# Expert rows fetched by indirect DMAs, and part of the experts' output added by DMAs into DRAM tables

### What is the reference?

```python
k = int(CAPACITY_FACTOR * N / E)                       # 1024 / 8 = 128 rows for each expert
route_prob = jax.nn.softmax(xf @ Ws + bs, axis=-1).T
route_vals, routes = jax.lax.top_k(route_prob, k)
xin = xf[routes]
h = jax.nn.gelu(jnp.einsum('ekd,edf->ekf', xin, W1) + b1[:, None, :])
out = jnp.einsum('ekf,efd->ekd', h, W2) + b2[:, None, :]
out = out * route_vals[..., None]
final = jnp.zeros((N, D), dtype=x.dtype).at[routes.reshape(-1)].add(out.reshape(-1, D))
```

### What was edited?

The layer-normed rows are stored to a DRAM table z_rows, and each expert's 128 rows are fetched from it by an indirect DMA on GpSimd's queue. Their row numbers come from matmuls of S with two new columns of prp (partition number and 128 times tile number). TensorE transposes the fetched rows. Of the eight experts' y, the first five (DE = 5) are added by indirect DMAs with addition to two DRAM tables, one that begins as x and one that begins as zeros, alternately; both tables are loaded back afterwards. The last three are split and scattered by TensorE as before, with S transposed for these only. S is now built expert by expert instead of tile by tile. The low parts of the gate and up weights are computed by VectorE in 16 pieces. The sum with the experts' output has two additions for each batch, and TensorE's filler matmuls (keep_clock) have new places and numbers.

```diff
+            def fetch(e):
+
+                pool.wait_ge(idx_ready, e + 1)
+                if e == 0:
+                    pool.wait_ge(z_stored, 16)
+                if e >= 4:
+                    pool.wait_ge(xg_in[e % 4], 16 * (e // 4))
+                g.indirect_dma_start(xg[:, e, :], None, z_rows, bass.IndirectOffsetOnAxis(ap=idx[:, e:e + 1], axis=0))\
+                 .then_inc(xg_in[e % 4], 16)
+
+            def add_rows(e):
+
+                pool.wait_ge(y2_ready, e + 1)
+                if e == 0:
+                    pool.wait_ge(x_stored, 16)
+                elif e == 1:
+                    pool.wait_ge(s_zeroed, 16)
+                else:
+                    pool.wait_ge(added[e % 2], 16 * (e // 2))
+                g.indirect_dma_start(s_rows if e % 2 else x_rows, bass.IndirectOffsetOnAxis(ap=idx[:, e:e + 1], axis=0),
+                                     y2s[:, e, :], None, compute_op=ALU.add).then_inc(added[e % 2], 16)
+
+            for e in range(E0):
+                fetch(e)
+            for e in range(DE):
+                add_rows(e)
...
+            rows = lambda a: a.rearrange("(t p) d -> p t d", p=P)
+            sp.wait_ge(zero_ready, 1)
+            sp.dma_start(rows(s_rows), zero[:].unsqueeze(1).broadcast_to([P, T, P])).then_inc(s_zeroed, 16)
...
+            sp.wait_ge(x1_ready, T)
+            sp.dma_start(rows(x_rows), xs[:]).then_inc(x_stored, 16)
+            sp.wait_ge(zn_ready, T)
+            sp.dma_start(rows(z_rows), z[:]).then_inc(z_stored, 16)
+            sp.wait_ge(x_stored, 16)
+            for w, (table, tile, back) in ((1, (s_rows, xb, [s_back] * B)), (0, (x_rows, xs, x_back))):
+                sp.wait_ge(added[w], 16 * ((DE + 1 - w) // 2))
+                for b in range(B):
+                    r = slice(TB * b, TB * b + TB)
+                    sp.dma_start(tile[:, r, :], rows(table)[:, r, :]).then_inc(back[b], 16)
...
-            def st_turn(t):
-                if t >= 2:
-                    pe.wait_ge(ST_ready, t - 1)
-                for e in range(E0):
-                    ins = tr(bank16(3 + t % 2)[:, P * e:P * e + P], S[:, t, e, :], ident16[:])
+            def slots_rows(e):
+
+                if e >= 2:
+                    pe.wait_ge(idx_ready, e - 1)
+                for t in range(T):
+                    if t % TB == 0:
+                        pe.wait_ge(S_ready, 2 * e + t // TB + 1)
+                    ins = mm(bank(2 + e % 2, 8 * (e // 2), 5), S[:, t, e, :], prp[:, t, e, :], start=(t == 0 and e < 2),
+                             stop=(t == T - 1), skip_group_check=True)
+                ins.then_inc(idx_done, 1)
+
+            def st_turn(e):
+
+                pe.wait_ge(pv_sum, 2)
+                if e > DE:
+                    pe.wait_ge(ST_ready, e - DE)
+                for t in range(T):
+                    ins = tr(bank16(3)[:, P * t:P * t + P], S[:, t, e, :], ident16[:])
                 ins.then_inc(st_done, 1)
 
-            for t in range(T):
-                for half in range(2):
-                    pe.wait_ge(S_ready, 2 * t + half + 1)
-                    for part in range(3):
-                        ins = mm(bank(half), zp[:, part, t, :],
-                                 S[:, t, 4 * half:4 * half + 4, :].rearrange("p e s -> p (e s)"),
-                                 start=(t == 0 and part == 0), stop=(t == T - 1 and part == 2))
-                for e in range(E0):
-                    ins = mm(bank(2, 3 * e, 3), S[:, t, e, :], prp[:, t, e, :], start=(t == 0 and e == 0),
-                             stop=(t == T - 1), skip_group_check=True)
-                if t == T - 1:
-                    ins.then_inc(gather_done, 1)
-                if t < T - 2:
-                    st_turn(t)
-            for t in range(T - 2, T):
-                st_turn(t)
+            def turn_rows(e):
+
+                pe.wait_ge(xg_in[e % 4], 16 * (e // 4 + 1))
+                if e >= 2:
+                    pe.wait_ge(xin_ready, e - 1)
+                tr(bank(4 * (e % 2), 0, P), xg[:, e, :], ident[:]).then_inc(xt_done, 1)
 
             def expert_h(e):
                 if e == 0:
                     pe.wait_ge(ld["w1"], 16)
                     pe.wait_ge(l1m_ready, 1)
-                pe.wait_ge(xin_ready, e // 4 + 1)
+                pe.wait_ge(xin_ready, e + 1)
                 if e >= 2:
                     pe.wait_ge(hg_ready, e - 1)
                 for f in range(FC):
@@ -1109,41 +1162,53 @@
                     pe.wait_ge(ld["w2"], 16)
                 pe.wait_ge(hg_ready, e + 1)
                 if e >= 2:
-                    pe.wait_ge(yp_ready, e - 1)
+                    pe.wait_ge(y_taken, e - 1)
                 for f in range(FC):
-                    ins = mm(bank(7 * (e % 2), 128, P), hg[:, e % 2, f, :], w2s[:, e, f, :], start=(f == 0), stop=(f == FC - 1))
+                    ins = mm(bank(7 if e % 2 == 0 else 1, 128, P), hg[:, e % 2, f, :], w2s[:, e, f, :], start=(f == 0),
+                             stop=(f == FC - 1))
                 ins.then_inc(y_done, 1)
 
-            def scatter(e):
-
-                pe.wait_ge(yp_ready, e + 1)
-                if e == 0:
-                    pe.wait_ge(ST_ready, T)
+            def scatter(b, e):
+
+                pe.wait_ge(yp_ready, e - DE + 1)
                 for t in range(TB):
                     for part in range(3):
-                        ins = mm(bank(3, P * t, P), ST[:, t, e, :], yp[:, e, part, :],
-                                 start=(e == 0 and part == 0 and t == 0), stop=(e == E0 - 1), skip_group_check=True)
+                        ins = mm(bank(3 + b, P * t, P), ST[:, e - DE, TB * b + t, :], yp[:, e - DE, part, :],
+                                 start=(e == DE and part == 0 and t == 0), stop=(e == E0 - 1), skip_group_check=True)
                 if e == E0 - 1:
                     ins.then_inc(sc_done, 1)
 
-            def scatter_late(t, e0, e1):
-
-                for e in range(e0, e1):
-                    for part in range(3):
-                        ins = mm(bank(4, P * (t - TB), P), ST[:, t, e, :], yp[:, e, part, :],
-                                 start=(e == 0 and part == 0 and t == TB), stop=(e == E0 - 1), skip_group_check=True)
-                if t == T - 1 and e1 == E0:
-                    ins.then_inc(sc_done, 1)
-
+            slots_rows(0)
+            keep_clock(KEEP["rows"], 6)
+            slots_rows(1)
+            keep_clock(KEEP["rows"], 6)
+            slots_rows(2)
+            keep_clock(KEEP["fetch"], 6)
+            turn_rows(0)
+            slots_rows(3)
             expert_h(0)
+            turn_rows(1)
+            slots_rows(4)
             for e in range(E0):
                 if e + 1 < E0:
                     expert_h(e + 1)
+                if e + 2 < E0:
+                    turn_rows(e + 2)
+                if e == 0:
+                    slots_rows(5)
                 expert_y(e)
-                if e > 0:
-                    scatter(e - 1)
-            scatter_late(TB, 0, 6)
-            scatter(E0 - 1)
+                if e < 2:
+                    slots_rows(6 + e)
+                if 2 <= e < 2 + E0 - DE:
+                    st_turn(e - 2 + DE)
+                if e == DE + 1:
+                    pe.wait_ge(ST_ready, E0 - DE)
+                    scatter(0, DE)
+            scatter(0, DE + 1)
+            scatter(1, DE)
+            scatter(1, DE + 1)
+            scatter(0, DE + 2)
+            scatter(1, DE + 2)
...
-            scatter_late(TB, 6, E0)
-            scatter_late(TB + 1, 0, 4)
             pe.wait_ge(l1m_ready, 1)
             pe.wait_ge(l1v_ready, 1)
-            pe.wait_ge(pv_sum, 1)
             turn_x2(0)
-            scatter_late(TB + 1, 4, E0)
+            keep_clock(KEEP["x2"], 6)
             raw_scores(0)
-            scatter_late(TB + 2, 0, E0)
-            scatter_late(TB + 3, 0, 4)
+            keep_clock(KEEP["raw"], 6)
             turn_probs(0)
-            scatter_late(TB + 3, 4, E0)
+            keep_clock(KEEP["turn"], 6)
             attend_1(0)
             turn_x2(1)
...
+            def low_weights(n0, n1):
+
+                for n in range(n0, n1):
+                    j, q = divmod(n, CUT)
+                    whole, hi, lo = ((gs, gate_hi, gate_lo), (us, up_hi, up_lo))[j]
+                    if q == 0:
+                        dve.wait_ge(split_hi, j + 1)
+                    r = slice(CHS * P // CUT * q, CHS * P // CUT * (q + 1))
+                    ins = v.tensor_tensor(lo[:, r], whole[:, r], hi[:, r].bitcast(F32), ALU.subtract)
+                    if q == CUT - 1:
+                        ins.then_inc(gate_split, 1)
...
-                if 2 <= k < 6:
-                    dve.wait_ge(zp_hi, k - 1)
-                    r = slice(2 * (k - 2), 2 * (k - 2) + 2)
-                    v.tensor_tensor(zr[:, r, :], z[:, r, :], zp[:, 0, r, :], ALU.subtract).then_inc(zr_ready, 1)
-                if 6 <= k < 10:
-                    q = k - 6
```

(162 more changed lines are left out.)

3 lines of the change are left out of this document (1 added, 2 removed).

### Where does the old version spend its time?

How to read it: one execution, slowest core, us unless ns; L and a number is a source line. 1 busy time by engine, 2 the same in 40 slices (tenths; PEclk the granted TensorE clock), 3 DMA queues, 4 the chain that set the end, 5 groups by cost and what they waited for, 6 DMA issues and landing times.

```text
span 243.5 us, 4505 instructions
## 1 busy us (share of the span) xinstructions
PE 222.6 (91%) x1603; PEld 169.4 (70%) x1603; DVE 178.2 (73%) x552; ACT 122.4 (50%) x235; POOL 110.6 (45%) x135
## 2 busy tenths in 40 slices
PE   6899999999998567999699988998999999999984
PEld 2866688888886223567699885767877777777752
DVE  2697988998916887970656758799799875665674
ACT  2089564744635940355645211948755554545440
POOL 6287579778951002039500015020236667767710
PEclk9799999999999999999999999999999999999999
DMA  4909180000008900000000000000000000001001
GB/s 118 330 18 285 47 357 0 1 4 0 0 3 296 392 5 0 3 0 3 1 3 0 3 0 0 3 1 1 0 3 0 0 1 3 0 0 43 0 3 43
DMA packets 5355, 11.99 MB, mean 49 GB/s; under 512 B 566, under 2 KB 4182, under 8 KB 4694
## 3 DMA queue, kind: packets, MB, share of 16 engines
q1 hardware_dynamic: 5185, 11.19, 13.1%
q10 hardware_dynamic: 148, 0.52, 0.5%
HBM read 11.16 MB, written 0.52 MB: 48 GB/s over the span
## 4 chain that ended last, share of the span: by engine, by line
PE 63%; DVE 23%; POOL 4%; ACT 3%; issue 3%; DMA 2%; SPq 0%; DVEq 0%; POOLq 0%; ACTq 0%
PE ps L1224 6%; PE ps L1226 5%; PE ps L1225 5%; PE ps L1083 4%; PE ps L1279 3%; PE ps L1264 3%; PE ps L1276 3%; PE ps L1277 3%; PE ps L992 3%; PE ps L1104 2%; PE ps L1114 2%; PE ps L955 2%; PE ps L1124 2%; DMA wk<-in_w_kv_dram 2%; DVE sm L1441 2%
## 5 line engine op out<-in xcount | busy, mean ns | idle before, releaser
L590 POOL TENSOR_TENSOR hw_lo<-hw,hw_hi 128x512 fp32r<-128x512 f32 x28 | 35.5, 1294 | 21.7 <-ACT hw_hi L807 21.7
L826 ACT ACTIVATE sg<-ps 128x512 f32<-128x512 f32 x34 | 20.1, 595 | 31.0 <-PE ps L1226 26.4
L1743 DVE TENSOR_TENSOR hw<-region,ps 128x512 f32<-128x512 f32 x32 | 21.1, 685 | 14.7 <-PE ps L1264 13.1
L1730 DVE TENSOR_TENSOR region<-sg,ps 128x512 f32<-128x512 f32 x34 | 23.1, 680 | 3.0 <-PE ps L1226 2.7
L474 POOL TENSOR_SCALAR veps<-mv 128x4 f32<-128x4 f32 (+3 forms) x8 | 1.9, 236 | 40.4 <-DVE mv L1339 36.5
L807 ACT ACTIVATE hw_hi<-hw 128x512 fp32r<-128x512 f32 x32 | 18.9, 624 | 1.9 <-DVE hw L1743 1.8
L839 PE MATMUL ps<-ones 128*128 128x512 bf16 x69 | 18.8, 401 | 1.0 <-POOL ones L451 1.0
L992 PE MATMUL ps<-U,region 128*128 128x128 f32 x160 | 19.2, 275 | 0.2 <-ACT region L674 0.2
L541 POOL TENSOR_TENSOR region<-region,rc 128x1024 f32<-128x1024 f32 x8 | 15.4, 1920 | 8.2 <-DVE rc L1442 8.1
L992 PEld LDWEIGHTS ps<-U,region 128*128 128x128 f32 x160 | 18.7, 192 | 0.4 <-issue 0.4
L1276 PE MATMUL ps<-hw_hi,dn_lo 128*128 128x512 f32 x34 | 17.2, 505 | 0.0
(11 more groups left out here) (308 smaller groups left out, 575.9 us busy)
## 6 DMA issues: line engine op xcount, KB each, us to landing
w1s<-in_w_dram SPq DMA_DIRECT2D x1, 2048.0 KB, 7.8
w2s<-in_w_dram SPq DMA_DIRECT2D x1, 2048.0 KB, 12.8
dn<-in_down_dram SPq DMA_DIRECT2D x1, 1088.0 KB, 7.4
gs<-in_gate_dram SPq DMA_DIRECT2D x1, 1088.0 KB, 5.1
us<-in_up_dram SPq DMA_DIRECT2D x1, 1088.0 KB, 7.3
wk<-in_w_kv_dram SPq DMA_DIRECT2D x1, 512.0 KB, 4.5
wqT<-in_wq_t_dram SPq DMA_DIRECT2D x1, 512.0 KB, 8.1
xs<-in_x_dram ACTq DMA_DIRECT2D x1, 512.0 KB, 7.2
```

The costliest lines, as they stand in the source:

```text
L590: g.tensor_tensor(hw_lo[:, n % 3, :], hidden(n), hw_hi[:, n % 3, :].bitcast(F32), ALU.subtract)\
L826: a.activation(sg[:, n % 2, :], bank(gate_bank(n)), ACT.Silu).then_inc(sg_ready, 1)
L1730: v.tensor_tensor(hu[:, n % NHU, :], sg[:, n % 2, :], bank(up_bank(n)), ALU.mult).then_inc(hu_ready, 1)
L1743: v.tensor_tensor(hw[:, m % NHW, :], hu[:, n % NHU, :], bank(4 + m % 2), ALU.mult).then_inc(hw_ready, 1)
```

### What were the times without the change?

| what | value |
|---|---|
| time, median of 3 runs | 245.63 us |
| the profiled execution's own time | 245.3 us |
| its span | 243.5 us |
| TensorE matmul busy | 222.6 us (91%) |
| VectorE busy | 178.2 us (73%) |
| ScalarE busy | 122.4 us (50%) |
| GpSimd busy | 110.6 us (45%) |
| mean granted TensorE clock | 0.991 |
| in 98 to 113 us: TensorE, VectorE, ScalarE, GpSimd busy | 15.00, 10.22, 6.33, 5.33 us |
| in 117 to 138 us: the same | 19.24, 14.45, 9.96, 2.20 us |

### What did the forecast say?

TensorE was taken to bound the stage between the slots and the sum with the experts' output. That sum starts about 10.7 us earlier, less 0.7 and 2: a gain of 8 us, to 237.5 us, range 234 to 243.5.

### Did it help?

| | before | after |
|---|---|---|
| time, median | 245.64 us (245.62 to 245.81, 4 runs) | 235.48 us (234.79 to 236.4, 4 runs) |
| span of the profiled execution | 243.5 us | 232.6 us |
| start of VectorE's last threshold comparison | 94.96 us | 94.66 us |
| first matmul of the first expert | 113.69 us | 103.50 us |
| first batch's sum with the experts' output ends | 138.40 us | 127.50 us |

What follows compares the result with a forecast made beforehand.

Steps and rivals of the forecast that it cites:

- The first expert starts near 104 us: Start of the expert loop: own eight one-hot tiles (1.3 us), row numbers and a fetch (4 us with issue) suffice, against 113.69.
- From the third expert on the y matmuls wait for VectorE, which builds all one-hots first; third y at 110.5 us: In the expert loop: 98.0 plus 10.5 us of one-hots plus about 2 for numbers places the third y.
- Six experts at 2.16 us each, then the last split and scatters, to 127 us: Rest of the expert loop on TensorE: six experts to 123.5 us, then about 3.5 for the last split and scatters.
- The chains of adding DMAs with the reload end near 127 us: DMA queues beside the expert loop: five y rows ready by about 118 us, chains with a 2.3 us reload end near 127.
- Two microseconds off for dependent DMAs and shared ports: At the sum with the experts' output: 2 us taken off the gain for dependent DMAs and shared ports.
- The second addition of 0.7 us: At the sum with the experts' output: 0.7 us taken off the gain for a second addition.
- The low parts of the weights are worth nothing on the chain: Low weight parts moved to VectorE, 16 pieces in gaps where it waits for TensorE: no gain expected on the chain.
- its 10.7 us: Start of the sum with the experts' output: about 10.7 us earlier than before, ahead of the amounts taken off.

### Why was the prediction right?

The forecast was 237.5 us, from 234 to 243.5; it measured 235.48. The direction and the main mechanism held: the experts start earlier, and the adding DMAs run beside the rest. The gain was 10.2 us where 8 were forecast. Three steps missed, and two others had the right number partly by luck.

**The main cause.** The kernel is faster because the first expert starts 9.9 us earlier: 8.84 us behind the last threshold comparison and no longer 18.73. It can start when 8 of the 64 one-hots, its row numbers and one fetch are done; before, TensorE gathered for all experts first. The other part, from the first expert to the sum with the experts' output, went from 24.71 to 24.00 us, although the row numbers and the transposes of fetched rows were added to it. Together they are the 10.6 us from the comparison to that sum, 43.44 before and 32.84 after.

Three changed kernels show what each half of the change does. With the one-hots built tile by tile, and fetches and adds as in the new kernel, the first expert started at 112.39 us, 17.33 behind the comparison, and the kernel took 245.39 us, which is the time before the change. The gather by TensorE is gone in that kernel too; so what counts is not that rows come by DMA, but that one expert can begin after 8 of 64 one-hots. With the rows fetched and all experts' y scattered by TensorE the stretch was 37.00 us, 6.4 less than before; from the first expert to the sum it took 26.86 us there, so the adding DMAs save 2.9 in that part. With y of five experts added by DMAs and the old gather the stretch was 38.54 us, 4.9 less.

Both of these had the low weights on VectorE, which alone are worth 1.04 us. Counted once, 5.4 + 3.9 + 1.0 = 10.3 us, close to the 10.6 measured, but in part by luck. The 3.9 contain 1.7 us from transposes left out of the old gather, which the fetch removes as well, and in the kernel with the fetch alone the first expert began 1.3 us later than in the new one. So the shares are good to one or two microseconds.

**The first expert starts near 104 us: right.** It started at 103.50 us, against 113.69 before. The step said that an expert needs only its own eight one-hot tiles, its row numbers and a fetch, with 4 us for the fetch and its issue. The fetch was issued at 99.11 us, so it was 4.39 us to the first w1. Filler matmuls are part of that: the fetch landed after 2.8 us, and they held TensorE until 102.93. In the kernel with the one-hots built tile by tile, where no filler stood in the way, it was 3.72 us (112.39 - 108.67). The fillers as placed cost the new kernel about 0.7 us by this, an estimate from the two traces. They can't simply go, though: with three of them instead of thirteen, in the kernel with the fetch alone, the granted clock fell to 0.50 in 103 to 105 us.

**From the third expert on the y matmuls wait for VectorE, which builds all one-hots first; third y at 110.5 us: the place was right, the cause wrong.** The third y began at 111.07 us, but the trace shows TensorE busy up to that moment with a transpose; VectorE had taken the first y at 110.87. Inside the loop the one-hots did hold TensorE once, ahead of the third w1 (one-hots to 107.65, row numbers at 107.69, in the chain of waits), for about 0.2 us: with the one-hots out of the way before the first expert, the third y came 7.35 us behind the first w1 instead of 7.57. Up to the eighth w2 the loop lasted as long, 18.54 us against 18.47. So the one-hots did not set the pace of the loop; TensorE's own sequence did. That the number agreed was luck: TensorE's path and VectorE's both come to about 111 us.

**Six experts at 2.16 us each, then the last split and scatters, to 127 us: right, in part by luck.** The first batch's first addition began at 125.96 us, and from the third y to the eighth it was 2.18 us for each expert. But w1 and w2 alone take 1.79 us (from one w1 to the next in the kernel with the adds alone). With the transposes of fetched rows and of S an expert took 2.4 us, and the last ones, which have less of them, 1.8 to 1.9. The step priced w1 and w2 too high and left the transposes out.

**The chains of adding DMAs with the reload end near 127 us: the number right, the prices not.** The last reload landed at 126.71 us. The forecast had only a store of 2.3 us to landing to go by; an adding DMA took 3.3 to 3.7 us, a fetch 2.5 to 3.1 and the reload on the chain 2.9.

**Two microseconds off for dependent DMAs and shared ports: the term that was mis-sized.** No row stood behind the 2 us. The DMAs ran beside TensorE's scatters, and the last addition waited 0.16 us for the reload. With the five adding DMAs left out and the reload kept the stretch was 32.72 us instead of 32.84: they cost 0.1 us, not 2. The second addition of 0.7 us was there as forecast. Without the 2 us the sum would have given about 235.5 us.

**The low parts of the weights are worth nothing on the chain: wrong.** In the kernel before, VectorE's first multiplication of y took 1.69 us, 0.29 in all others, and ended 0.1 us behind GpSimd's last subtraction. With these subtractions moved to VectorE and nothing else changed, it took 0.29 us and the kernel 0.9956 of its time (0.9921 to 0.9990), 1.0 us less. The step looked at where VectorE had room and not at what GpSimd's work did to VectorE. It did not spoil the number, because the forecast laid out the new kernel's experts at an even pace, without that wait, and so had the gain in its 10.7 us unseen. The Trainium skill, SBUF — State Buffer, section "SBUF: two separate sides", says that a VectorE instruction in a two-port mode and a GpSimd instruction take one pair of ports by an exclusive lock, and that the loser waits for the whole instruction. The trace agrees in kind: 1.69 us with GpSimd's subtractions beside it, 0.29 us without. It waited longer than one instruction, though: a subtraction took 0.72 us, and the multiplication ended only behind the last of them.

**GpSimd as a limit: it was none.** A fetch held GpSimd for 0.99 us and an adding DMA for 1.58 us on average, 15.7 us for all thirteen, in a stretch of 32.84.

How near the DMA chain is to the end is shown by two kernels. With the adds alone the chain from the first adding DMA to the end of the reload took 16.2 us instead of 14.8, and the sum waited 1.03 us for it; with the one-hots built tile by tile it took 15.5 us, and the sum waited 0.64.

### What carries over to other kernels?

An indirect DMA in place of a gather by matmuls pays where it lets the first consumer start before all the indices are known; order the producer by consumer, or the gain is gone. Before work is moved to a queue of dependent DMAs, add up the chain from its first input to the reload (here 14.8 to 16.2 us for five adds in two tables) and compare it with the work that runs beside it; it is free only as long as it is the shorter. When one of several equal instructions takes many times as long as the others in a trace, look at what the other engines do at its end: here that row held a microsecond that no count of busy time showed. And read what the chain of waits names last before a start: here it was filler matmuls, not the fetch that the start was thought to wait for.

### What did the runs show of the hardware that was not expected?

The load of x at the start sets when everything else begins, and its time varies. In the chains of waits of the new kernel and of the one without adding DMAs:

```profile
2.82 6.89 DMA xs<-in_x_dram
```

```profile
2.83 8.70 DMA xs<-in_x_dram
```

The threshold comparison began at 94.66 and 96.51 us in these two, a difference of 1.85 us for 1.81 us of loading. In the adds-alone kernel the load took 8.67 us and the comparison began at 96.43. Over the profiled executions of all eight kernels the load took 6.9 to 8.7 us, and the comparison began 87.8 us plus the time of the load behind the start of the span each time, within 0.1 us. That accounts for up to 1.85 us between two runs; where the rest of the spread of up to 3.5 us comes from is not shown. Because of this the stretch was used.

Short waits of TensorE cost more than themselves when the clock falls behind them. The kernel with the adds alone and the one with the one-hots built tile by tile left TensorE idle for 2.00 and 1.60 us ahead of the sum. Behind it the granted clock was 0.50 in 138 to 142 and in 139 to 140 us, the 1.2 GHz level, and from the sum to the end of the span they took 106.0 and 105.7 us. The new kernel, idle for 1.12 us there, kept 1.00 and took 105.1.

The GpSimd time of a fetch did not depend on VectorE's one-hots: 0.94 to 0.96 us for each but the first, which took 1.26, both in the new kernel, where one-hots run beside all but the last, and with the one-hots done before, where none do. The same page of the Trainium skill, in the same section, warns that a VectorE instruction of the locking kind keeps GpSimd from writing a DMA's descriptors; on the fetches here no such delay is seen, but no trace here shows that these one-hots (0.164 us each) are of that kind. The other way round there is a small one at times: with the adds alone, VectorE's multiplication took 0.50 and 0.62 us for the second and third expert, during GpSimd's adding DMAs, against 0.29 to 0.34 for the others. In the new kernel it took 0.29 us each time, though six of the eight began during adding DMAs.
